# One stationary tile of high and low dt weights, folded and turned by a small product, in a fused Mamba and MLP kernel

### What is the reference?

```python
h = rmsnorm(hidden_states, ln1_w)
zxbcdt = h @ w_in.T                       # 512 -> 1284 columns, the last 4 are dt
z, xs, Bs, Cs, dt = jnp.split(zxbcdt, [512, 640, 768, 1280], axis=-1)
...
dt = jax.nn.softplus(dt + dt_bias)        # per token and head
A = -jnp.exp(A_log)
a = (dt * A).reshape(B, c, Q, H).transpose(0, 1, 3, 2)
...
cs = jnp.cumsum(a, axis=-1)               # decay inside chunks of 128 tokens
Xdt = Xc * dtc[..., None]
```

### What does the change do?

The dt columns of the high and low weights are put side by side in a stationary tile of 8 columns per 128 features, `w_dt`. Two passes per 128 features, with the high and the low part of the input, replace three; rows 0 to 3 of the result hold the products of the high weights, rows 4 to 7 those of the low ones (the product of the two low parts, left out before, is in it). A float32 product with `fold`, a 128x4 matrix of zeros and ones, adds the two sets of rows and turns the result at once, in place of the transpose against the 128x128 identity.

```diff
+    w_dt = sb("w_dt", [KT, 2 * H], F32R)
+    fold = sb("fold", [H])
...
-                    cols = slice(COL_DT, COL_DT + H)
+                    psum = bank[B_XB][0:2 * H, DT_COL:DT_COL + T1]
                     for k in range(KT):
-                        pe.wait_ge(win_lo_ready, k + 1)
-                        mm = three(bank[B_XB][0:H, DT_COL:DT_COL + T1],
-                                   [(win_hi[:, k, cols], win_lo[:, k, cols], hT_hi[:, k, :], hT_lo[:, k, :])],
-                                   k == 0, k == KT - 1)
+                        pe.wait_ge(w_dt_ready, 2 * (k + 1))
+                        nc.tensor.matmul(psum, w_dt[:, k, :], hT_hi[:, k, :], start=k == 0, stop=False)
+                        mm = nc.tensor.matmul(psum, w_dt[:, k, :], hT_lo[:, k, :], start=False, stop=k == KT - 1)
                     mm.then_inc(dt_summed, 1)
...
-                            t = nc.tensor.transpose(bank[B_XB][:, DT_COL + c * P:DT_COL + (c + 1) * P],
-                                                    dt_feat[:, tok], ident[:])
+                            t = nc.tensor.matmul(bank[B_XB][:, DT_COL + c * H:DT_COL + (c + 1) * H],
+                                                 dt_feat[:, tok], fold[:], start=True, stop=True)
...
-                nc.scalar.activation(dt_feat[0:H, :], bank[B_XB][0:H, DT_COL:DT_COL + T1],
+                nc.scalar.activation(dt_feat[0:2 * H, :], bank[B_XB][0:2 * H, DT_COL:DT_COL + T1],
                                      ACT.Copy).then_inc(dt_copied, 1)
...
-                raw = bank[B_XB][:, DT_COL:DT_COL + T1].rearrange("p (c t) -> p c t", c=CPT)[:, :, 0:H]
-                bias = par[:, PAR_DTB:PAR_DTB + CPT * H].rearrange("p (c h) -> p c h", c=CPT)
-                V.tensor_tensor(dt_v[:].rearrange("p (c h) -> p c h", c=CPT), raw, bias, ALU.add).then_inc(dt_step, 1)
+                V.tensor_tensor(dt_v[:], bank[B_XB][:, DT_COL:DT_COL + CPT * H], par[:, PAR_DTB:PAR_DTB + CPT * H],
+                                ALU.add).then_inc(dt_step, 1)
...
                 V.tensor_tensor(win_lo[:, k, COL_XBC:], raw_in[:, k, COL_XBC:], win_hi[:, k, COL_XBC:].bitcast(F32),
                                 ALU.subtract).then_inc(win_lo_ready, 1)
+                dve.wait_ge(win_lo_ready, k + 1)
+                cols = slice(COL_DT, COL_DT + H)
+                V.tensor_copy(w_dt[:, k, 0:H], win_hi[:, k, cols].bitcast(F32)).then_inc(w_dt_ready, 1)
+                V.tensor_copy(w_dt[:, k, H:2 * H], win_lo[:, k, cols].bitcast(F32)).then_inc(w_dt_ready, 1)
...
+            pool.wait_ge(consts_ready, 2)
+            G.tensor_tensor(fold[:], ident[:, 0:H], ident[:, H:2 * H], ALU.add)
```

More of the change, by code:

```diff
@@ L224, in build @@
         consts_ready, win_hi_ready, win_lo_ready = sem("consts_ready"), sem("win_hi_ready"), sem("win_lo_ready")
+        w_dt_ready = sem("w_dt_ready")
         wz_hi_ready, wz_lo_ready = sem("wz_hi_ready"), sem("wz_lo_ready")
```

### What did one profiled run look like?

How to read it: one execution, slowest core, us unless ns; L and a number is a source line. 1 busy time by engine, 2 the same in 40 slices (tenths; PEclk the granted TensorE clock), 3 DMA queues, 4 the chain that set the end, 5 groups by cost and what they waited for, 6 DMA issues and landing times.

```text
span 1193.7 us, 16031 instructions
## 1 busy us (share of the span) xinstructions
PE 1111.8 (93%) x5382; PEld 917.0 (77%) x5382; DVE 581.6 (49%) x1339; ACT 314.0 (26%) x601; POOL 360.0 (30%) x305
## 2 busy tenths in 40 slices
PE   5788988889689899999999999999999999999996
PEld 4666777678468688888888888888888888888885
DVE  6889888897853515432542253225215214314314
ACT  5445555556221112111211121112112111112110
POOL 6554645454779851000000005992000000000000
PEclk9889999899899899999999999999999999999998
DMA  5111121101244230200020004340200200200200
GB/s 204 45 36 62 38 70 53 62 36 61 88 150 124 80 97 1 88 2 18 0 88 0 18 17 143 106 124 27 71 19 18 70 18 2 86 18 1 71 1 35
DMA packets 35901, 66.95 MB, mean 56 GB/s; under 512 B 4112, under 2 KB 4112, under 8 KB 35728
## 3 DMA queue, kind: packets, MB, share of 16 engines
q1 hardware_dynamic: 35856, 66.37, 17.0%
HBM read 49.58 MB, written 16.78 MB: 56 GB/s over the span
## 4 chain that ended last, share of the span: by engine, by line
PE 76%; DVE 12%; issue 7%; POOL 2%; ACT 1%; DMA 0%; DVEq 0%; ACTq 0%; SPq 0%; POOLq 0%
PE bank L458 24%; PE bank L460 24%; PE bank L459 24%; DVE acc L990 4%; PE bank L585 1%; PE bank L469 1%; PE bank L525 1%; DVE dt_p L966 1%; DVE state L1009 1%; PE bank L529 1%; DVE ysum L1019 1%; DVE y_lo_b L1027 1%; PE bank L517 1%; DVE xin L924 1%; PE bank L534 0%
## 5 line engine op out<-in xcount | busy, mean ns | idle before, releaser
L458 PE MATMUL bank<-hf_hi,slot_hi 128*128 128x512 f32 x800 | 313.1, 391 | 5.7 <-DVE prod L1144 5.7
L460 PE MATMUL bank<-hf_hi,slot_lo 128*128 128x512 f32 x800 | 312.1, 390 | 0.0
L459 PE MATMUL bank<-hf_lo,slot_hi 128*128 128x512 f32 x800 | 312.0, 390 | 0.0
L1144 DVE TENSOR_TENSOR prod<-bank,prod 128x512 f32<-128x512 f32 x100 | 69.0, 690 | 458.1 <-PE bank L460 458.1
L458 PEld LDWEIGHTS bank<-hf_hi,slot_hi 128*128 128x128 f32 x800 | 150.7, 188 | 37.3 <-DVE prod L1144 6.1
L460 PEld LDWEIGHTS bank<-hf_hi,slot_lo 128*128 128x128 f32 x800 | 150.6, 188 | 31.5
L459 PEld LDWEIGHTS bank<-hf_lo,slot_hi 128*128 128x128 f32 x800 | 150.8, 188 | 31.1
L1237 POOL TENSOR_TENSOR slot_hi<-stage,one 128x512 fp32r<-128x512 f32 x75 | 84.3, 1124 | 292.0 <-DMA stage<-in_w_ffn 292.0
L813 ACT ACTIVATE prod<-bank 128x512 f32<-128x512 f32 x100 | 59.8, 598 | 373.2 <-PE bank L460 371.6
L458 PE MATMUL bank<-slot_hi,act_hi 128*128 128x512 f32 x400 | 156.3, 391 | 0.0
L460 PE MATMUL bank<-slot_hi,act_lo 128*128 128x512 f32 x400 | 155.8, 390 | 0.0
(11 more groups left out here) (150 smaller groups left out, 1288.1 us busy)
## 6 DMA issues: line engine op xcount, KB each, us to landing
stage<-in_w_ffn SPq DMA_DIRECT2D x75, 256.0 KB, 2.6
xin<-in_x SPq DMA_DIRECT2D x18, 256.0 KB, 3.0
xres<-in_x SPq DMA_DIRECT2D x16, 256.0 KB, 2.6
h_scratch<-h1b SPq DMA_DIRECT2D x16, 256.0 KB, 2.9
xh_scratch<-xres SPq DMA_DIRECT2D x16, 256.0 KB, 2.0
res<-xh_scratch SPq DMA_DIRECT2D x16, 256.0 KB, 4.8
x_scratch<-res SPq DMA_DIRECT2D x16, 256.0 KB, 2.1
xf<-x_scratch SPq DMA_DIRECT2D x16, 256.0 KB, 2.9
```

What stands on the lines that cost most here:

```text
L458: nc.tensor.matmul(psum, ah, bh, start=start and i == 0, stop=False)
L459: nc.tensor.matmul(psum, ah, bl, start=False, stop=False)
L460: mm = nc.tensor.matmul(psum, al, bh, start=False, stop=stop and i == n - 1)
L1144: V.tensor_tensor(prod[:], bank[B_UP][:], prod[:], ALU.mult).then_inc(prod_ready, 1)
```

### What were the times without the change?

| | |
|---|---|
| time, median of 3 runs | 1197.89 us (1197.87 to 1198.91) |
| span of the profiled execution | 1193.7 us |
| TensorE busy | 1111.8 us (93%) |
| TensorE weight loads busy | 917.0 us (77%) |
| VectorE busy | 581.6 us (49%) |
| ScalarE busy | 314.0 us (26%) |
| GpSimd busy | 360.0 us (30%) |
| mixer tile, 159 to 196 us: TensorE, VectorE busy | 32.33, 31.93 of 37.00 us |

### What was predicted before the run?

The prediction took the mixer tiles' path, alternating between TensorE and VectorE, as the bound. It summed 2.1 us gained over seven tiles less 0.7 us in the prologue to 1.4 us: 1197.9 becomes 1196.5 us, range 1193.8 to 1199.0.

### Faster or slower?

Run time stayed within half a per cent, up by 0.31%.

| | before | after |
|---|---|---|
| time, median | 1197.89 us (7 runs, 1195.52 to 1198.95) | 1201.59 us (7 runs, 1199.93 to 1202.78) |
| span of the profiled execution | 1193.7 us | 1199.4 us |
| TensorE busy | 1111.8 us | 1117.1 us |
| VectorE busy | 581.6 us | 576.9 us |
| transfers of queue 14 (instructions) | 19 | 29 |

The ratio is 1.0031, with a 95% interval of 1.002 to 1.0042: 3.7 us slower, where I had forecast 1.4 us faster.

What follows compares the result with a forecast made beforehand.

Steps and rivals of the forecast that it cites:

- 0.7 us lost in the prologue: Prologue: eight small copies add about 1.6 us to VectorE before the first projection; four passes saved give back 0.9.
- The step that the forecast stood on: Mixer tiles: VectorE waits 1.5 us per tile for the turned dt, so a shorter TensorE dt stretch should shorten the loop.
- The saving on TensorE: Mixer tile: four narrow passes fewer save 0.45 us, fold products cost 0.04 to 0.27 us over the transposes; net about 0.3.
- The 2.1 us: Steady part: the net gain of about 0.3 us per tile, taken over seven mixer tiles.
- My strongest way to a slower time: Fold products take 0.7 us and the prologue's 1.6 us come through in full: about 1199.8 us; slower given 0.08.

### Why was the prediction wrong?

The main cause of the loss is the eight copies put on VectorE, and not the passes or the fold. With the copies made by ScalarE and everything else as changed, the kernel took 1196.73 us (ratio to before 1.0003, 0.9991 to 1.0016) against 1201.59 us with them on VectorE. With the copies on VectorE, TensorE's wait for them and nothing else changed it took 1199.82 us (1.0022, 1.0013 to 1.0031).

**How the copies cost time.** Not by the time they run. I had counted 1.6 us more on VectorE ahead of the first projection, and 0.7 us lost in the prologue. The copies took 3.7 us in all, since three of the eight took 0.89 to 1.11 us each, and the first bias add, VectorE's first use of the turned dt, came 2.8 us later (21.60 against 18.79 us), 0.76 us of it since the normalization had started later. But the first `xin` behind the prologue (the normalized input of the next tile, which TensorE then transposes) was 1.12 us late (40.22 against 39.10 us), with the same 0.76 us in it, so about 0.4 us are the change's. With the copies on ScalarE the bias add was 2.3 us late and that `xin` 1.0 us, and no loss of time was measured.

What the copies do is to lengthen VectorE's stream ahead of the mixer's loop. The trace records 152 instructions ahead of it before and 160 after the change, and 290 in a round of the loop (152 of the engine, the others of its sequencer). From then on the loop fetches instructions again in each later round: ten transfers between 150 and 310 us, where the kernel before has none. From the branch that jumps back to the next instruction pass 4.02 and 3.82 us, against 0.27 and 0.24 us before, and VectorE's first operation of a round came 2.07 and 1.66 us behind the product it waits for, where it had come 0.21 us behind it. The same ten transfers appear in every kernel with eight or more instructions put ahead of the loop, with 3.2 to 5.6 us behind each branch (the copies alone, eight memsets, twelve memsets), and in none without, with 0.24 to 0.27 us (copies on ScalarE, eight memsets behind the loop, fewer passes). That the loop's place brings the transfers and the stop at the branch is shown. How late the first operation is depends on what the stop runs beside: with eight memsets 4.20 and 3.96 us passed behind the branch, but the product ended 3.8 us behind it, and the operation came only 0.66 and 0.45 us behind the product. The Trainium skill, in "Advanced Engine Details and Errata", section ISA Cache, says that an engine's instruction cache, TensorE's aside, holds two lines of 256 instructions each. The traces do not contradict that: the loop ends at the 442nd recorded instruction before and at the 450th after the change, and 63 to 70 instructions that the profile does not record ahead of them would put one within two lines and the other past them. That is an estimate from the section's figure; no run here shows where a line ends.

**How much that is.** In the changed kernel's trace the two tiles at the jumps took 1.2 and 1.0 us longer from GpSimd's `ldt` (the product that makes a chunk's decay factors) to the next `xin`, and the other tiles were as before within 0.05 us. That is 2.2 us of the 5.7 us between the two profiled spans. Another 1.65 us stand where TensorE's clock differs: seven stretches from `xin` to `ldt`, in which VectorE's next step waits for TensorE, took 54.1 us against 52.4. In the trace of the kernel before, two of these tiles ran at a granted clock of 1.00 and took 6.3 us, one at 0.62 and took 9.02; after the change all were at 0.77 to 0.79 and took 7.4 to 7.95. The rest is 1.1 us up to the first `xin` behind the prologue, 0.76 us of it from the later start, and 0.9 us behind the last `xin`. With the copies alone the two jumps cost 3.2 and 2.9 us. But with twelve memsets the late starts were 1.31 and 0.68 us and the time was not measurably changed (1.0004, 0.999 to 1.0019), and with eight memsets it was 3.7 us longer (1.0031, 1.0017 to 1.0044) while the one trace shows 0.4 us in these two tiles. Eight memsets behind the loop, with no transfers, gave 1.0014 (0.9995 to 1.0033), which excludes neither. So how much of the 3.7 us the stops at the branch make up on average, and whether the clock's worse pattern follows from them, stays open.

**The step that the forecast stood on failed: the dt stretch of TensorE is not on the path.** I had read VectorE's wait of 1.5 us for the turned dt as the place where a shorter stretch is paid out, at 0.3 us per tile. With four narrow passes left out and nothing added, 0.46 us less on TensorE per tile, the time stayed at 1197.38 us (1.0, 0.999 to 1.0011); 3.2 us over the seven tiles would have been a ratio of 0.9973. This is VectorE in a tile of the kernel before, and GpSimd beside it:

```profile
124.54 0.17 DVE L939 TENSOR_TENSOR dt_v<-bank,par 128x8 f32<-128x8 f32 x1 [1.56 <-PE bank L497]
...
127.43 0.82 DVE L1027 TENSOR_TENSOR y_lo_b<-ysum,y_hi_b 128x512 fp32r<-128x512 f32 x1 [0.70 <-ACT y_hi_b L753]
128.18 4.67 DVE L990 SCALAR_TENSOR_TENSOR acc<-u,par,acc 128x256 f32<-128x256 f32 x7
```

```profile
120.91 1.29 POOL L1283 TENSOR_TENSOR ldt<-ldt,mdt 128x512 f32<-128x512 f32 x1 [7.88 <-ACT ldt L763]
122.15 1.30 POOL L1264 TENSOR_TENSOR ysum<-ysum,zs 128x512 f32<-128x512 f32 x1
123.40 1.29 POOL L1288 TENSOR_TENSOR cdec<-xbc,dec 128x512 f32<-128x512 f32 x1
124.64 1.06 POOL L1294 TENSOR_TENSOR xw<-xb_tok,ldt 128x512 f32<-128x512 f32 x1
125.65 1.05 POOL L1254 TENSOR_TENSOR at_hi<-tri,das_hi 128x512 fp32r<-128x512 f32 x1
126.65 1.05 POOL L1254 TENSOR_TENSOR at_lo<-tri,das_lo 128x512 fp32r<-128x512 f32 x1
```

And the same tile after the change:

```profile
126.56 0.17 DVE L939 TENSOR_TENSOR dt_v<-bank,par 128x8 f32<-128x8 f32 x1 [1.20 <-PE bank L499]
...
129.55 1.08 DVE L1028 TENSOR_TENSOR y_lo_b<-ysum,y_hi_b 128x512 fp32r<-128x512 f32 x1 [2.38 <-ACT y_hi_b L755]
130.54 4.67 DVE L991 SCALAR_TENSOR_TENSOR acc<-u,par,acc 128x256 f32<-128x256 f32 x7
```

```profile
123.29 1.28 POOL L1288 TENSOR_TENSOR ldt<-ldt,mdt 128x512 f32<-128x512 f32 x1 [9.38 <-ACT ldt L765]
...
129.04 1.03 POOL L1259 TENSOR_TENSOR at_lo<-tri,das_lo 128x512 fp32r<-128x512 f32 x1
```

Measured from the start of GpSimd's `ldt`, `y_lo_b` (the low part of the mixer's output, made from the tiles `ysum` and `y_hi_b`) starts at 6.52 us before and at 6.26 after, so the change did bring it forward. But it ends at 7.34 us in both, and the convolution begins at 7.27 and 7.25 us: what `y_lo_b` gains at its start it loses in its duration, behind GpSimd's last product `at_lo`, which ends at 6.79 and 6.78 us. GpSimd's six products run back to back from the exponential on, which TensorE feeds ahead of the dt stretch. The Trainium skill, in "SBUF — State Buffer", section "SBUF: two separate sides", says that a VectorE operation with two inputs in SBUF and a GpSimd operation that reads SBUF share one pair of ports under an exclusive lock, and that the one that comes second blocks until the other's instruction is done. The trace agrees: the same `y_lo_b` takes 0.82 us, 1.08 us and, with eight narrow passes, 1.30 us, the longer the earlier it starts, with its end in one place.

**The saving on TensorE was sized rightly, and is worth nothing.** I had estimated 0.25 to 0.48 us for the two fold products, on the ground that each is two instructions with a weight load of 128 columns behind which nothing hides. They are four instructions and take 0.44 us (0.55 us in one tile of seven), against 0.21 us for the transposes. So TensorE has about 0.24 us less per tile, within the 0.2 to 0.4 that I had forecast, and the bias add starts 0.36 us earlier behind GpSimd's `ldt` (3.27 against 3.63 us). The 2.1 us that I had made of it over seven tiles did not come.

**My strongest way to a slower time** gave the fold 0.7 us and the prologue its full 1.6 us, 1199.8 us in all. The time was above even that, for another reason: the fold took 0.44 us, and the place of VectorE's loop stood in no term of the sum.

### What carries over to other kernels?

An engine's wait shows who came last there; it does not show that the time would be won. Ask what the next operations run into: here a second engine's row of products ended in one fixed place and took back whatever TensorE saved. And a few small operations in the prologue are not free if a long loop follows them on the same engine: look at the instruction queue's transfers at the loop's jumps in both traces, and at the time from the branch to the sequencer's next instruction. If the transfers are new, try the operations on another engine, as with the copies on ScalarE here, or make them fewer.

### What did the runs show of the hardware?

- At a jump back of VectorE's loop with instruction transfers, 3.2 to 5.6 us passed from the branch to the next instruction, against 0.24 to 0.27 us without. The first operation came later by what the engine it waits for did not hide: 2.07 and 1.66 us behind the product after the change, 4.12 and 3.75 with the copies alone, 1.31 and 0.68 with twelve memsets, 0.66 and 0.45 with eight. The profile names a wrong releaser for such a wait, or "issue". The ten transfers hold 0.08 MB in all, 8 KB each.
- The late start can grow behind the jump: with the copies alone, seven convolution steps of VectorE took 6.21 us instead of 4.67, with four of GpSimd's products beside them where the kernel before has two.
- Eight copies of four columns on VectorE took 0.15 to 0.17 us, but three of them 0.89 to 1.11 us, each beside a product of GpSimd.
- TensorE's granted clock at the start of a mixer tile, behind its wait of about 2.9 us for VectorE, falls out differently from tile to tile in one execution. The same stretch of 29 matmul instructions took 6.3 us at a granted clock of 1.00, 7.4 to 8.0 us at 0.77 to 0.79, and 9.0 us at 0.62; the matmuls in it stand at either of the two levels, 2.4 or 1.2 GHz. Two tiles more or less of one kind move the time of an execution by 2 to 3 us, which is the size of what was to be measured here.
